# Second norm by accumulators, routing choices for three tiles at once

### Which function is being tuned?

```python
# x: (1250, 768), 12 heads of 64
x = x + relu(res + agg)                 # res = layernorm(x) @ W_res per head, agg = attention sums / denom
h = layernorm(x)                        # (x - mean) / sqrt(var + 1e-5)
scores = softmax(h @ gate_w.T)          # 32 experts
topk_w, topk_idx = top_k(scores, 2)
topk_w = topk_w / (topk_w.sum(-1) + 1e-20)
# each expert: gelu(h W1 + b1), gelu(. W2 + b2), . W3 + b3, . Wl + bl
x = x + (sel * topk_w[:, :, None]).sum(1)
```

### What does the change do?

The second norm has no statistics instructions any more: the addition that makes the row also sums it (accum_out), and ScalarE squares the row less its mean with a sum, and takes the root. VectorE starts the next tile's sum before it normalizes the last one. TensorE issues a tile's residual products ahead of the transposes, and the gate products a tile later. Choices and ranks are made for tiles 0 to 2, 3 to 5, 6 to 8 together and for tile 9 alone, on VectorE; GpSimd makes numbers (slb), ex and the one-hots of tiles 0 to 5, VectorE the one-hots of the rest. The numbering constants (pid) are made by GpSimd ahead of the attention.

```diff
+TRIOS = ((0, 3), (3, 6), (6, 9), (9, 10))
...
 # SyncE
-            sp.wait_ge(x1_ready, NT)
+            sp.wait_ge(sd2_ready, NT)
             load_expert(3, 3)
...
 # GpSimd
-            def choices(t):
...
-            def positions(t):
...
+            def numbers(n):
+                lo, hi = TRIOS[n]
+                pool.wait_ge(m_ready, n + 1)
...
+                g.tensor_tensor(ex[:, lo:hi, :], lg[:, lo:hi, :], mx8[:, lo:hi, 0:1].broadcast_to([P, hi - lo, NX]),
+                                ALU.subtract).then_inc(ex_lg, 1)
...
             pool.wait_ge(rden_ready, 1)
-            for t in range(3):
+            for t in range(NT):
                 scale(t)
             for i in range(2, WSLOTS):
                 g.memset(xg[i], 0.0).then_inc(xg_zeroed, 1)
-            for t in range(NT - 1):
-                if t + 3 < NT:
-                    scale(t + 3)
-                choices(t)
-                if t:
-                    one_hots(t - 1)
-                positions(t)
-            one_hots(NT - 2)
+            for n in range(2):
+                numbers(n)
+                one_hots(n)
+            numbers(2)
...
 # VectorE
-                v.scalar_tensor_tensor(bt, agg4[:, t, :, 0:D], 0.0, bt, ALU.max, ALU.add).then_inc(x1_ready, 1)
+                v.scalar_tensor_tensor(bt, agg4[:, t, :, 0:D], 0.0, bt, ALU.max, ALU.add,
+                                       accum_out=s1[:, t % 2:t % 2 + 1]).then_inc(x1_ready, 1)
                 dve.wait_ge(x1_ready, t + 1)
                 if t >= 2:
+                    dve.wait_ge(h2_ready, t - 1)
+                v.tensor_scalar(nmean[:, t % 2:t % 2 + 1], s1[:, t % 2:t % 2 + 1], -1.0 / F, None, ALU.mult)\
+                    .then_inc(mean2_ready, 1)
+
+            def norm2(t):
+                dve.wait_ge(h2_ready, t)
+                dve.wait_ge(sd2_ready, t + 1)
+                link(v.reciprocal(rstd[:, :], sd2[:, t % 2:t % 2 + 1]))
...
-                norm(t, base[:, t], xg[t % 2].rearrange("p (c q) -> p q c", c=C6), var2_ready, sd2_ready, h2_ready)
+                v.tensor_scalar(xg[t % 2].rearrange("p (c q) -> p q c", c=C6),
+                                base[:, t].rearrange("p (q c) -> p q c", c=C6),
+                                nmean[:, t % 2:t % 2 + 1], rstd[:, 0:1], ALU.add, ALU.mult).then_inc(h2_ready, 1)
...
+            def choices(n):
+                lo, hi = TRIOS[n]
+                both = [P, 2 * (hi - lo), NX]
+                dve.wait_ge(maxed_index, hi)
+                link(v.tensor_copy(ixf[:, lo:hi, :], ix8[:, lo:hi, 0:2]))
+                link(v.tensor_tensor(mk[:, lo:hi].rearrange("p t k n -> p (t k) n"), ..., ALU.is_equal))
...
+                v.tensor_tensor(msum[:, lo:hi, :], mk[:, lo:hi, 0, :], mk[:, lo:hi, 1, :], ALU.add).then_inc(m_ready, 1)
+            def positions(n):
+                dve.wait_ge(rank_done, n + 1)
...
-            link(v.tensor_single_scalar(p_int[:, :], p_int[:, :], 7, ALU.bitwise_and))
-            link(v.tensor_copy(p_low[:, :], p_int[:, :]))
-            link(v.tensor_scalar(p_low[:, :], p_low[:, :], 2.0, None, ALU.mult))
-            link(v.tensor_scalar(pid[:, :, :, 0], pid[:, :, :, 0], p_low[:, 0:1], None, ALU.subtract))
-            link(v.tensor_scalar(pid[:, :, :, 1], pid[:, :, :, 1], p_low[:, 0:1], None, ALU.add))
             for t in range(NT):
-                x1_norm(t)
+                x1_sum(t)
                 if t:
-                    largest(t - 1)
+                    norm2(t - 1)
+                if t >= 3:
+                    largest(t - 3)
+                if t in (5, 8):
+                    choices(t // 3 - 1)
+                if t in (6, 9):
+                    positions(t // 3 - 2)
             z9 = NT - 1
+            norm2(z9)
+            largest(NT - 3)
+            largest(NT - 2)
+            choices(2)
             dve.wait_ge(h2_turned, NT)
             v.tensor_copy(xgT[z9 % 2][:, 3:6, :], ...).then_inc(h2T_ready, 1)
+            positions(2)
+            one_hots(2)
             largest(z9)
...
 # ScalarE
+            def deviation2(t):
+                act.wait_ge(mean2_ready, t + 1)
+                a.activation(agg4[:, t, :, 0:D], base[:, t].rearrange("p (h e) -> p h e", e=D), ACT.Square,
+                             bias=nmean[:, t % 2:t % 2 + 1], accum_out=sq[:, t % 2:t % 2 + 1]).then_inc(sq_ready, 1)
+                act.wait_ge(sq_ready, t + 1)
+                a.activation(sd2[:, t % 2:t % 2 + 1], sq[:, t % 2:t % 2 + 1], ACT.Sqrt, bias=eps[:, 0:1],
+                             scale=1.0 / F).then_inc(sd2_ready, 1)
...
 # TensorE
             residual(0)
             residual(1)
-            for t in range(NT):
-                turn2(t)
+            for t in range(NT - 1):
                 if t + 2 < NT:
                     residual(t + 2)
...
+                if t in (5, 8):
+                    ranks(t // 3 - 1)
+                turn2(t)
+                if t:
+                    gates(t - 1)
+            gates(NT - 2)
+            turn2(NT - 1)
             pe.wait_ge(summed, 2 * NT)
-            for t in range(NT - 1):
-                slots(t)
-            ranks(NT - 1)
-            slots(NT - 1)
+            slots(0)
+            slots(1)
+            ranks(2)
+            gates(NT - 1)
+            slots(2)
+            ranks(3)
+            slots(3)
```

More of the change, by code:

```diff
@@ L187, in gnn_moe_kernel @@
         msum = carve(sm, NT * 6 * NX, [NT, NX], BF16)
-        rkm = [carve(sm, NT * 6 * NX + NT * NX // 2 + 2 * NX * i, [2, NX]) for i in range(2)]
+        rkm = carve(sm, NT * 6 * NX + NT * NX // 2, [3, 2, NX])
         gmT = carve(hres, 16 * HID, [NP], parts=NX)
@@ L217, in gnn_moe_kernel @@
         zeros = sb("zeros", [P, 1])
+        eps = sb("eps", [P, 1])
+        s1 = sb("s1", [P, 2])
+        nmean = sb("nmean", [P, 2])
+        sq = sb("sq", [P, 2])
+        sd2 = sb("sd2", [P, 2])
         iota_p = sb("iota_p", [P, P], F16)
@@ L222, in gnn_moe_kernel @@
         pid = sb("pid", [P, NT, 2, 2])
-        p_int = sb("p_int", [P, 1], I32)
-        p_low = sb("p_low", [P, 1])
+        pid_hi = sb("pid_hi", [P, NT, 2], BF16)
         valid = sb("valid", [P, 1])
@@ L296, in gnn_moe_kernel @@
          w_ready, mult_done, edge_done, agg_added, wide_iota, wide_step, attention_done, small_turned,
-         smallT_ready, rden_ready, res_done, scaled, summed, x1_ready, var2_ready, sd2_ready, h2_ready,
+         smallT_ready, rden_ready, res_done, scaled, summed, x1_ready, mean2_ready, sq_ready, sd2_ready, h2_ready,
          h2_turned, h2T_ready, logits_done, logits_read, maxed, maxed_index, ex_in,
-         ex_lg, ex_made, ex_ready, m_ready, m_last, rk_read, rkm_ready, rank_summed, slb_ready, sl_last, wk_ready,
+         ex_lg, ex_made, ex_ready, m_ready, rank_summed, slb_ready, sl_last, wk_ready,
          slw_ready, slw_done, rank_done, gm_ready, gm_turned, gmT_ready, sl_ready,
@@ L310, in gnn_moe_kernel @@
              "w_ready mult_done edge_done agg_added wide_iota wide_step attention_done small_turned "
-             "smallT_ready rden_ready res_done scaled summed x1_ready var2_ready sd2_ready h2_ready "
+             "smallT_ready rden_ready res_done scaled summed x1_ready mean2_ready sq_ready sd2_ready h2_ready "
              "h2_turned h2T_ready logits_done logits_read maxed maxed_index ex_in "
-             "ex_lg ex_made ex_ready m_ready m_last rk_read rkm_ready rank_summed slb_ready sl_last wk_ready slw_ready slw_done rank_done gm_ready gm_turned gmT_ready sl_ready "
+             "ex_lg ex_made ex_ready m_ready rank_summed slb_ready sl_last wk_ready slw_ready slw_done rank_done gm_ready gm_turned gmT_ready sl_ready "
              "slots_done slots_ready bias_done base_ready xg_zeroed xg_turned xgT_a xgT_d "
@@ L483, in _ @@
             ch.link(g.memset(zeros[:, :], 0.0))
+            ch.link(g.memset(eps[:, :], LN_EPS))
             ch.link(g.memset(limit[0:1, 0:1], MAX_RANGE))
@@ L496, in _ @@
                                     base=LAST - 1, pattern=[[0, 1]], channel_multiplier=-1))
-            ch.link(g.iota(p_int[:, :], pattern=[[0, 1]], base=0, channel_multiplier=1))
-            ch.link(g.iota(pid[:, :, :, 0], pattern=[[2 * P, NT], [0, 2]], base=-4096, channel_multiplier=2,
+            ch.link(g.iota(pid[:, :, :, 1], pattern=[[2 * P, NT], [1, 2]], base=-4096, channel_multiplier=2,
                            allow_small_or_imprecise_dtypes=True))
-            ch.link(g.iota(pid[:, :, :, 1], pattern=[[0, NT], [1, 2]], base=0, channel_multiplier=0,
-                           allow_small_or_imprecise_dtypes=True))
+            ch.link(g.tensor_copy(pid_hi[:, :, :], pid[:, :, :, 1]))
+            ch.link(g.tensor_copy(pid[:, :, :, 0], pid_hi[:, :, :]))
+            ch.link(g.tensor_tensor(pid[:, :, :, 1], pid[:, :, :, 1], pid[:, :, :, 0], ALU.subtract))
             pool.sem_inc(const2_ready, 1)
@@ L549, in positions @@
-            def positions(t):
[L551 to L559, removed]
+            def numbers(n):
```

(145 more changed lines are left out.)

### What did one profiled run look like?

One profiled execution on the slowest core, in us unless ns is written; L12 is line 12 of the kernel. 1 busy time (PEld: TensorE's weight loads), 2 busy tenths in 40 slices (PEclk: granted clock), 3 DMA queues, 4 the chain that ended last, 5 costly groups with the idle time before them and its releaser, 6 DMA issues.

```text
span 668.7 us, 10026 instructions
## 1 busy us (share of the span) xinstructions
PE 583.8 (87%) x3131; PEld 436.4 (65%) x3131; DVE 391.6 (59%) x823; ACT 221.6 (33%) x614; POOL 301.5 (45%) x432
## 2 busy tenths in 40 slices
PE   1873799999999999958773899999999999999792
PEld 0762455555555555558773888888888888888450
DVE  3796699599888999998884222222222222222188
ACT  1564334744333343102232333333333333333100
POOL 2305777777777776045884422333322223321100
PEclk9995889999999999966775799999999999999855
DMA  8864888998888988041117279999998999993295
GB/s 258 318 242 160 308 293 292 375 355 309 310 310 286 313 315 307 14 150 72 71 49 278 75 268 349 326 337 319 332 325 310 339 319 336 322 333 116 87 411 222
DMA packets 58873, 175.78 MB, mean 263 GB/s; under 512 B 10271, under 2 KB 27063, under 8 KB 58323
## 3 DMA queue, kind: packets, MB, share of 16 engines
q1 hardware_dynamic: 38995, 95.90, 40.4%
q0 software_dynamic: 17680, 79.05, 33.1%
q10 hardware_dynamic: 2160, 0.37, 0.3%
HBM read 160.64 MB, written 24.45 MB: 277 GB/s over the span
## 4 chain that ended last, share of the span: by engine, by line
PE 70%; DVE 11%; POOL 8%; issue 4%; DMA 3%; ACT 1%; ACTq 1%; DVEq 0%; POOLq 0%
PE bank L1453 27%; PE bank L1626 13%; PE bank L1593 13%; PE bank L1600 9%; PE duo L1380 4%; DMA ring<-edge_rows,si 2%; POOL ring L524 2%; DVE bns L653 2%; POOL ohr L558 2%; DVE xs L1139 2%; PE bank L1574 1%; POOL aggw L534 1%; DVE xs L1027 1%; PE bank L1557 1%; DVE aggw L673 1%
## 5 line engine op out<-in xcount | busy, mean ns | idle before, releaser
L1453 PE MATMUL bank<-ring,ohr 128*128 128x390 f32 x628 | 211.0, 498 | 6.8 <-DVE ring L796 6.8
L524 POOL DMA_INDIRECT ring<-edge_rows,si x157 | 156.9, 999 | 83.0 <-PE bank L1453 45.0
L1453 PEld LDWEIGHTS bank<-ring,ohr 128*128 128x128 f32 x628 | 120.1, 192 | 93.2 <-issue 10.9
L796 DVE TENSOR_TENSOR ring<-ring,duo 128x780 f32<-128x780 f32 x157 | 147.3, 960 | 1.2 <-ACT duo L1215 1.2
L595 POOL DMA_INDIRECT y<-ring,so x32 | 32.6, 1018 | 158.0 <-DVE ring L1048 150.4
L1041 DVE TENSOR_SCALAR ring<-bank,bT 128x128 f32<-128x128 f32 x64 | 22.5, 351 | 109.1 <-PE bank L1600 106.0
L1380 PE MATMUL duo<-ident,ring 128*128 128x128 f32 x312 | 49.5, 301 | 17.6 <-DVE ring L660 11.0
L1048 DVE TENSOR_SCALAR ring<-bank,slot_v 128x384 f32<-128x384 f32 x32 | 19.8, 618 | 74.7 <-PE bank L1626 74.7
L1380 PEld LDWEIGHTS duo<-ident,ring 128*128 128x128 f32 x312 | 39.9, 156 | 19.7 <-DVE ring L660 12.5
L1204 ACT ACTIVATE ohr<-iota_p,ndm 128x128 f32<-128x128 f16 x157 | 49.7, 387 | 6.7 <-DVE flags L761 6.7
L1593 PE MATMUL bank<-ring,aggw 128*128 128x128 f32 x384 | 46.8, 280 | 0.0
(11 more groups left out here) (222 smaller groups left out, 811.3 us busy)
## 6 DMA issues: line engine op xcount, KB each, us to landing
aggw<-in_L_ffn_W SPq DMA_DIRECT2D x16, 768.0 KB, 4.6
aggw<-in_L_ffn_Wl SPq DMA_DIRECT2D x16, 768.0 KB, 9.9
aggw<-in_L_ffn_W SPq DMA_DIRECT2D x32, 256.0 KB, 6.6
ring<-y SPq DMA_DIRECT2D x9, 768.0 KB, 9.2
ring<-in_L_ffn_W SPq DMA_DIRECT2D x8, 768.0 KB, 4.5
ring<-in_L_ffn_Wl SPq DMA_DIRECT2D x8, 768.0 KB, 9.7
hres<-in_L_ffn_W SPq DMA_DIRECT2D x8, 768.0 KB
hres<-in_L_ffn_Wl SPq DMA_DIRECT2D x8, 768.0 KB
```

The costliest lines, as they stand in the source:

```text
L524: g.indirect_dma_start(ring[:, j % SLOTS * FX:(j % SLOTS + 1) * FX], None, h_dram, bass.IndirectOffsetOnAxis(si[:, j:j + 1], 0), bounds_ch ...
L796: v.tensor_tensor(G[:, k, :, 1:DX], G[:, k, :, 1:DX], w.unsqueeze(2).broadcast_to([P, H, D1]), ALU.mult).then_inc(mult_done, 1)
L1453: ins = T.matmul(pair(g, i), ohr[:, j % SLOTS, :], G[:, j % SLOTS, i * HH:(i + 1) * HH, 1:DX], start=(j == GROUPS[g]), stop=(j == GROUPS[g ...
```

### How long did it take before?

| what | us |
|---|---|
| median of 3 runs | 666.84 |
| the profiled execution | 670.49 |
| its span | 668.7 |
| PE busy | 583.8 (87%) |
| DVE busy | 391.6 (59%) |
| POOL busy | 301.5 (45%) |
| ACT busy | 221.6 (33%) |

### What happened to the run time?

Faster: a run takes 2.6% less time than it did.

The changed kernel took 649.74 us (median of 4 runs, 649.29 to 650.37) against 666.77 us (median of 4 runs of the kernel before, 666.35 to 669.75): a ratio of 0.9735, with a 95% interval of 0.971 to 0.976. It is 17.0 us faster, which lies 0.8 us outside the predicted range, on its fast side. The profiled execution of the changed kernel took 649.95 us. That of the kernel before (670.49 us) was 3.7 us over its median, and its stage begins 2.1 us later than that of the changed kernel (286.71 against 284.57 us), so the traces are compared stage by stage and not by their spans.

A forecast was written before the change was run, and what follows sets the result against it. The prediction took GpSimd's per-tile loop as the limit before, TensorE's own work after. Gains of 8 us (periods), 1.5 us (constants) and about 2.7 us (tail), less about 2 us (gather), sum to 10 us: 656.6 us, range 650.5 to 662.5.

The forecast's parts named there:

- GpSimd set the pace, and TensorE waited for it through its queue: Between attention and experts: waits run through GpSimd, 6.32 us per scaling; TensorE waits about 1.1 to 1.6 us per tile.
- VectorE needs 4.7 us per tile after: Same stage: VectorE loses 1.12 us of statistics, keeps 3.40 us, gains about 1.3 us of small steps per tile.
- TensorE's own work is about 5.2 us per tile, so the period becomes 5.4 us: Same stage: TensorE's work at the mixed clock, about 5.2 us per tile; new period taken as 5.4 us.
- The period term: Tiles between attention and experts: nine periods, each 0.9 us shorter at 5.4 us, give 8 us.
- The constants moved ahead are worth 1.5 us: Numbering constants made ahead of the attention give 1.5 us; scaling and first residual products then come last.
- The tail gains 2.7 us: End of the stage: the tail no longer waits for GpSimd's last tiles, about 2.7 us gained.
- The gather meets the weight loads for 2 us: First expert gather, 3.62 us, comes sooner after the last normalization, meeting weight loads of experts 2 and 3: about 2 us lost.
- The slower end that I had named: TensorE at half clock all stage, 6.6 us per tile, gather meeting loads in full: about 670 us; slower given chance 0.04.

### Why the direction was right and the size wrong

The main cause of the 17.0 us is that two limits of nearly the same height were lifted together. Before, GpSimd's routing went round once per tile (6.3 us), and VectorE's serial chain of additions, statistics, root and norm needed almost as much: of the 53 us between 297 and 350 us it waited for other engines in only 5.5 us. With the new routing alone the kernel took 662.84 us, and its tiles still 6.18 us each (6.26 before), with VectorE, which now made the routing's small steps too, waiting for 3.2 of 54 us. With the new norm and order alone it took 662.95 us: its tiles came at 4.61 us each, but the routing on GpSimd fell behind, and the way from the last gate product to the experts took 19.77 us in place of the 8.99 us of the whole change. Each part alone gains 4.7 to 4.9 us (the kernel before took 667.69 us beside these two), the two together 17.0 us (666.77 to 649.74 us). Both parts hold the scalings of all ten tiles put in front on GpSimd, whose share no run separates. The norm and the order bring the pace, 4.41 us per tile in the end; the routing on VectorE keeps it from being given back in the tail.

Point by point:

- **GpSimd set the pace, and TensorE waited for it through its queue: half right.** The chain ran through GpSimd. But moving the routing to VectorE changed the pace by only 0.08 us per tile, since VectorE's sequence lay some 0.7 us behind (an estimate) and took on some 0.5 us of it. The prediction had counted what VectorE loses and gains, so it priced the two together and not the first alone.
- **VectorE needs 4.7 us per tile after: nearly right.** The estimate was 3.40 us of large instructions and 1.3 us of small ones. Measured were 4.41 us per tile, with VectorE busy for 18.59 of 20 us between 306 and 326 us. That VectorE sets the pace now is shown by giving it the statistics back: 1.33 us of work per tile cost 1.14 us of pace, and the kernel took 660.74 us.
- **TensorE's own work is about 5.2 us per tile, so the period becomes 5.4 us: the step that failed.** The prediction held that TensorE's own work would bind once GpSimd was out of the way. The 5.2 us were TensorE's busy time in the stage of before, taken at the clock of that stage, and carried over as if the clock were a property of the work. The granted clock between 300 and 330 us was 0.73 before and 0.94 after, and TensorE was busy for 24.96 of these 30 us after, which at 4.41 us per tile is some 3.7 us of work per tile (an estimate; 5.1 us before, from 24.40 us and 6.26 us). So TensorE did not bind, and VectorE's 4.41 us became the period. At the upper level (2.4 GHz) the transposes of a tile took 0.87 us and its gate products 1.42 us; at the half level (1.2 GHz) they took 1.54 and up to 2.77 us. Before, a tile at the half clock took 6.31 us on TensorE (307.68 to 313.99 us), which would not have let VectorE run at 4.41 us. The period term was worth 14.8 us over eight tiles (6.26 to 4.41 us), and I had put it at 8 us over nine. Whether the steadier supply of work raised the clock or the clock let the supply be steady, no run separates.
- **The constants moved ahead are worth 1.5 us: mis-sized, 0.3 us.** From the first residual product to the first transposes it went from 9.82 to 9.54 us. VectorE no longer corrects the constants, but now waits 1.65 us for the first scaling, and ScalarE loads its table for the square root in the chain (1.28 us), behind the first square; VectorE stood idle for 0.63 us in front of the reciprocal that needs the root. Before, the load ran at 275.9 us, in idle time ahead of the stage. With the new routing alone, which leaves the load there, this way took 8.77 us.
- **The tail gains 2.7 us: right.** From the last gate product to the experts it went from 11.54 to 8.99 us with the gather, and from 7.92 to 5.24 us without it, by 2.68 us.
- **The gather meets the weight loads for 2 us: wrong, 0.13 us.** It took 3.75 us against 3.62 us. I took it to come much sooner after the last normalization; it started 14.2 us after it, and 14.8 us after it before (345.79 - 331.60 and 365.88 - 351.10 us), with the gate products of the last three tiles in the way near the half clock (2.46, 2.74 and 2.77 us). The DMA share was 1.04 between 333 and 340 us, 0.83 up to 346 us and 0.30 from there to 350 us, so the loads were nearly through when the gather ran.

With the sizes put right, 14.8 + 0.3 + 2.55 (the last with the gather in it) and 0.2 us between tile 8 and the last gate product give the 17.8 us that the stage lost. The period term was 6.8 us too low. The constants were put 1.2 us too high and the gather 1.9 us too dear, two errors that nearly cancel by luck. The slower end that I had named, TensorE at the half clock throughout at 6.6 us per tile, did not come about in the kernel itself; the kernel with TensorE's old order shows what it looks like (clock 0.72 between 300 and 330 us, 7.52 us per tile, 674.13 us). There VectorE waits for the residual products for some 3.3 us per tile, and these wait for VectorE's norm: the two engines take turns, and the half clock lengthens TensorE's turn by some 1.5 us (an estimate).

### What carries over to other kernels?

When the chain of waits names one engine, look for the next limit right under it before you price its removal: here each of two changes alone gave 4.7 to 4.9 us and the two together 17.0 us. TensorE's time per tile, read at a low granted clock while it waits for others, is no bound for a version in which it does not wait; work it out from rows at both levels. And when an engine is made to run one tile ahead, everything that it reads must be issued one tile further ahead too: the same kernel with the old order of products took 674.13 us, where the kernel before took 667.69 us.

### What did the runs show of the hardware?

A table load of ScalarE can come into the chain by what is put ahead of the instruction that needs it: before, it ran at 275.90 us while ScalarE had nothing to do for another 17.75 us, now it stands behind a square that waits for VectorE. The chain of waits after, at the start of the stage (L1306 the first square with the readout of its sum, L1309 the load and the root):

```profile
289.94 1.03 ACT aggw L1306 x2
290.99 1.28 ACT L1309
292.28 0.30 ACT sd L1309
```

The Trainium skill, page "ScalarE: Activation LUTs", section "What ACT_TABLE_LOAD costs", gives about 1283 ns for the load itself; the trace agrees, with 1.28 us. The same section adds about 1380 ns of drain to every switch; here the root began 1.29 us after the load began, and the measurement decides.

VectorE was slower in places while GpSimd was at its scalings, which lasted to 305.2 us. VectorE's timeline after, the same addition twice among the scalings and once behind them:

```profile
299.37 0.97 DVE L931 SCALAR_TENSOR_TENSOR xs<-aggw,xs 128x768 f32<-128x768 f32 x1
...
303.83 2.22 DVE L931 SCALAR_TENSOR_TENSOR xs<-aggw,xs 128x768 f32<-128x768 f32 x1
...
308.75 0.96 DVE L931 SCALAR_TENSOR_TENSOR xs<-aggw,xs 128x768 f32<-128x768 f32 x1
```

What decides is which of the two began first. When the addition of 299.37 us began, the running scaling (from 297.40 us, 2.13 us long) had 0.16 us left: the addition was not delayed, but the scaling that began behind it, at 299.49 us, took 2.18 us. The addition of 303.83 us began just after a scaling had begun (303.77 us, 1.47 us long, so 1.41 us were left): the scaling ran at its full pace and the addition took 1.26 us longer. The norms that began at 296.42 and 300.66 us, with 1.0 us of a scaling left, took 1.86 and 1.90 us, against 1.11 us behind 306 us. The ten scalings together took 19.24 us, though the first took 1.48 us. The Trainium skill, page "SBUF — State Buffer", section "SBUF: two separate sides", says that VectorE, when its instruction has two inputs in that memory or runs in a mode with two ports, and GpSimd share a pair of ports as an exclusive lock: whichever starts first holds it for its whole instruction, and the other waits. The trace agrees for the additions, whose two inputs lie there; that the norm, with one input, ran in such a mode, no row shows.
